# Neighbour lists of a sparse attention kernel: shortlists of two steps first, slots dealt over the partitions, and tiles put on steps by a model of the gathers

## What was changed

Four things change.

- **Two levels of lists.** After each odd step of a unit the winners of two steps (128 a group row) are cut to the 32 best (`shortlist`), in the projection's steps too. The unit's list is then taken from at most four such shortlists (128 wide, where it was 512), and `merge` copies shortlists. `merge` moves behind the next step's first chunk in TensorE's program.
- **Slots dealt.** Within each half of 32, the slot of rank 8r + e goes to place 4e + r. Two instructions write the two halves of `slots_twice`.
- **Steps and units.** `tile_steps` follows a model in which a gather also waits for the sums of the tile four before; up to tile 24 there is at most one tile to a step. The units go from 5 of 8, 4 of 4, 4 of 2 tiles to 4, 6 and 4.
- **Epilogue.** On ScalarE the normalisation stands behind the third chunk of a step instead of the second, the store behind the fourth instead of the third.

```diff
@@ -44,7 +48,7 @@
 
 
 
-UNIT_TILES = (8,) * 5 + (4,) * 4 + (2,) * 4
+UNIT_TILES = (8,) * 4 + (4,) * 6 + (2,) * 4
 CHUNKS = 4
 STEPS = TILES
 ADJ_RING = 5
@@ -52,6 +56,10 @@
 RING = 4
 HEAD = BATCHES // CHUNKS
 GATHER_STEPS = 0.8
+INDEX_LAG = 2.6
+ROWS_LAG = -0.2
+SUMS_LAG = 2.05
+EVEN = 24
 JB = 8
 
 
@@ -83,16 +91,22 @@
 
 def tile_steps(units):
 
-    steps, free = [], 0.0
+
+    steps, summed, free = [], [], 0.0
     for u in units:
-        ready = u.final + 2.6
         for _ in range(u.n):
-            free = max(free, ready) + GATHER_STEPS
-            steps.append(int(free + 0.2))
+            t = len(steps)
+            start = max(free, u.final + INDEX_LAG, summed[t - RING] if t >= RING else 0.0)
+            free = start + GATHER_STEPS
+            step = math.ceil(free + ROWS_LAG)
+            if t >= 2:
+                step = max(step, steps[t - 2] + 1)
+            if t >= 1:
+                step = max(step, steps[t - 1] + (t < EVEN))
             if u.final == STEPS - 1:
-                steps[-1] = max(STEPS, steps[-1])
-    for t in range(2, len(steps)):
-        steps[t] = max(steps[t], steps[t - 2] + 1)
+                step = max(step, STEPS)
+            steps.append(step)
+            summed.append(step + SUMS_LAG)
     return steps
 
 
@@ -150,7 +164,8 @@
         row_bit = sb("row_bit", [P, 2, PAIRS, BITS], I32)
         bit_mask = sb("bit_mask", [P, BITS], I32)
         winners = sb("winners", [P, OCTET, SEGS * 8])
-        merged = sb("merged", [P, OCTET * SEGS * 8])
+        shortlists = sb("shortlists", [P, OCTET // 2, SHORT])
+        remaining = sb("remaining", [P, OCTET // 2 * SHORT])
         slots = sb("slots", [P, SLOTS])
         slots_twice = sb("slots_twice", [P, 2, SLOTS])
         words = sb("words", [P, TILES * PAIRS], I32)
@@ -167,7 +182,7 @@
         result = sb("result", [P, 2, D])
         recip = sb("recip", [P, 2])
         density = sb("density", [P, TILES])
-        full = sb("full", [P, 2, len(units)])
+        full = sb("full", [P, 3, len(units)])
         stats = sb("stats", [P, 2, BLOCK * BATCH, 6])
         mean_var = sb("mean_var", [P, 2, BLOCK * BATCH, 2])
         std = sb("std", [P, 2, BLOCK * BATCH])
@@ -243,6 +258,7 @@
         result_ready = sem("result_ready")
         out_stored = [sem(f"out_stored{i}") for i in range(2)]
         list_order = sem("list_order")
+        shortlisted = sem("shortlisted")
         s1_order = sem("s1_order")
         logits_order = sem("logits_order")
         finish_order = sem("finish_order")
@@ -523,10 +539,10 @@
                     if c == 0:
                         for t in tiles(k - 1):
                             exponents(t)
-                    if c == 1:
+                    if c == 2:
                         for t in tiles(k - 2):
                             normalise(t)
-                    if c == 2:
+                    if c == 3:
                         for t in tiles(k - 3):
                             store(t)
             for q in range(2):
@@ -588,19 +604,19 @@
             def merge(i):
 
                 u = units[i]
-                pe.wait_ge(keys_taken, u.final + 1)
+                pe.wait_ge(shortlisted, (u.final + 1) // 2)
                 if i > 0:
                     pe.wait_ge(index_ready, i)
-                wide = u.n * SEGS * 8
+                wide = u.n // 2 * SHORT
                 for part in range(u.split):
                     last = nc.tensor.matmul(lists_ps[0:u.groups, part * wide:(part + 1) * wide],
                                             ident[:, part * u.groups:(part + 1) * u.groups],
-                                            winners[:, 0:u.n, :].rearrange("p o c -> p (o c)"),
+                                            shortlists[:, 0:u.n // 2, :].rearrange("p o c -> p (o c)"),
                                             start=True, stop=True)
                 last.then_inc(parts_merged, 1)
 
             def turn_slots(i):
-                pe.wait_ge(slots_ready, i + 1)
+                pe.wait_ge(slots_ready, GROUP_COLS * (i + 1))
                 rows = slice(0, units[i].groups)
                 nc.tensor.transpose(lists_ps[:, rows], slots_twice[rows, :, :].rearrange("p a c -> p (a c)"),
                                     ident[rows, rows]).then_inc(slots_turned, 1)
@@ -631,8 +647,6 @@
             pe.wait_ge(scaled_ready, OCTET)
             pe.wait_ge(column_ready, 1)
             for k in range(last_step + 1):
-                if k - 1 in number and units[number[k - 1]].split > 1:
-                    merge(number[k - 1])
                 if k < STEPS:
                     number_columns(k, unit_of_step[k])
                 for c in range(CHUNKS):
@@ -649,6 +663,8 @@
                         spread_s1(0)
                     if c == 0 and k - 2 in number and number[k - 2] < len(units) - 1:
                         turn_slots(number[k - 2])
+                    if c == 0 and k - 1 in number and units[number[k - 1]].split > 1:
+                        merge(number[k - 1])
                     if c == 1:
                         for t in tiles(k - 1):
                             weigh(t)
@@ -760,26 +776,43 @@
                     last = nc.vector.max(winners[:, k - u.first, s * 8:(s + 1) * 8], by_seg[:, s, :])
                 last.then_inc(keys_taken, 1)
 
+            def pick(top, taken, left, order):
+
+                rounds = top.shape[1] // 8
+                for r in range(rounds):
+                    picked = nc.vector.max(top[:, 8 * r:8 * r + 8], taken)
+                    if r < rounds - 1:
+                        order.link(picked)
+                        order.link(nc.vector.match_replace(left, top[:, 8 * r:8 * r + 8], taken, TAKEN))
+                        taken = left
+                return picked
+
+            def shortlist(k, u, order):
+                j = (k - u.first) // 2
+                dve.wait_ge(keys_taken, k + 1)
+                pick(shortlists[:, j, :], winners[:, 2 * j:2 * j + 2, :].rearrange("p o c -> p (o c)"), remaining[:, :],
+                     order).then_inc(shortlisted, 1)
+
             def list_unit(i, order):
                 u = units[i]
                 rows = slice(0, u.groups)
+                pairs = u.n // 2
                 own = winners[:, 0:u.n, :].rearrange("p o c -> p (o c)")
                 top = slots[rows, :]
-                dve.wait_ge(keys_taken, u.final + 1)
+                dve.wait_ge(shortlisted, (u.final + 1) // 2)
                 nc.vector.reduce_max(full[:, 0, i:i + 1], own.rearrange("p (n e) -> p n e", e=8)[:, :, 7], AX)
-                taken, left = own, own
+                nc.vector.reduce_max(full[:, 2, i:i + 1], shortlists[:, 0:pairs, SHORT - 1], AX)
+                taken = shortlists[:, :, :].rearrange("p o c -> p (o c)")
                 if u.split > 1:
                     dve.wait_ge(parts_merged, sum(v.split > 1 for v in units[:i + 1]))
-                    taken, left = lists_ps[rows, :], merged[rows, :]
-                for r in range(SLOTS // 8):
-                    order.link(nc.vector.max(top[:, 8 * r:8 * r + 8], taken))
-                    if r < SLOTS // 8 - 1:
-                        order.link(nc.vector.match_replace(left, top[:, 8 * r:8 * r + 8], taken, TAKEN))
-                        taken = left
+                    taken = lists_ps[rows, 0:OCTET // 2 * SHORT]
+                order.link(pick(top, taken, remaining[rows, :], order))
                 nc.vector.tensor_copy(full[rows, 1, i:i + 1], top[:, SLOTS - 1:SLOTS])
-                nc.vector.tensor_scalar(
-                    slots_twice[rows, :, :], top.rearrange("p (o c) -> p o c", o=1).broadcast_to([u.groups, 2, SLOTS]),
-                    MIDDLE * N, None, ALU.add).then_inc(slots_ready, 1)
+                for g in range(GROUP_COLS):
+                    nc.vector.tensor_scalar(
+                        slots_twice[rows, g, :].rearrange("p (h e r) -> p h r e", h=2, e=SLOT_STEP),
+                        top.rearrange("p (h r e) -> p h r e", h=2, e=SLOT_STEP),
+                        MIDDLE * N, None, ALU.add).then_inc(slots_ready, 1)
 
             def place_unit(i, order):
                 u = units[i]
@@ -923,6 +956,8 @@
                 for t in tiles(k + 1):
                     if t % OCTET == 0 and t > 0:
                         take_s1(t // OCTET)
+                if k < STEPS and (k - unit_of_step[k].first) % 2 == 1:
+                    shortlist(k, unit_of_step[k], listing)
                 if k in number:
                     list_unit(number[k], listing)
                     if k == HEAD - 1:
```

More of the change, by code:

```diff
@@ L1 @@
+import math
 import numpy as np
@@ L21 @@
 SLOTS = P // 2
+SLOT_STEP = 8
+SHORT = 32
 PAIRS = 8
```

## What the kernel has to compute

```python
h = jnp.maximum(_layernorm(x, axis=-1), 0.0)
# the layer, with h as inp, ALPHA = 0.2:
h = inp @ W1 + b1
e = jax.nn.leaky_relu((h @ a1)[:, None] + (h @ a2)[None, :] + b2, ALPHA)
attention = jnp.where(adj > 0, e, jnp.float32(-1000000000000.0))
attention = jax.nn.softmax(attention, axis=1)
h_prime = attention @ h
out = x + jax.nn.elu(h_prime)
```

## Where the time went without the edit

| | before |
|---|---|
| median of 3 runs | 975.36 us |
| the profiled execution, its time | 978.46 us |
| its span | 976.7 us |
| mean granted TensorE clock | 0.854 |
| busy PE / DVE / ACT / POOL | 71% / 53% / 61% / 56% |
| DMA, moved and mean rate | 337.09 MB, 345 GB/s |
| chain that ended last, by engine | DMA 36%, DVE 22%, PE 15%, issue 9%, ACT 9%, POOL 7% |
| its costliest lines | adj_sb<-adj 35%, PE L624 8%, ACT L471 8%, POOL L454 7%, DVE L775 6%, DVE L777 3% and 3% |
| idle of ACT before L471 | 193.4 us, of it 190.7 for the adj loads |
| idle of POOL before L454 | 269.7 us, of it 150.7 issue |

### Its profile

How to read it: one execution, slowest core, us unless ns; L and a number is a source line. 1 busy time by engine, 2 the same in 40 slices (tenths; PEclk the granted TensorE clock), 3 DMA queues, 4 the chain that set the end, 5 groups by cost and what they waited for, 6 DMA issues and landing times.

```text
span 976.7 us, 9893 instructions
## 1 busy us (share of the span) xinstructions
PE 689.6 (71%) x2613; PEld 408.7 (42%) x2654; DVE 514.7 (53%) x1926; ACT 600.4 (61%) x498; POOL 549.2 (56%) x557
## 2 busy tenths in 40 slices
PE   1788786675867687668767768676787777777554
PEld 0555563243533354335434534243353433345343
DVE  8667666332472337322751346463734557777752
ACT  0666565776767667666775666666566666567411
POOL 2111111477637772777167743777777575777762
PEclk9999998786977887778887877998987897898777
DMA  8999999999999999999999999999999999999321
GB/s 300 322 344 362 361 359 361 391 390 373 382 358 394 391 387 371 382 375 367 369 372 392 369 369 356 394 374 359 365 329 375 349 378 364 367 371 373 99 62 47
DMA packets 115336, 337.09 MB, mean 345 GB/s; under 512 B 20084, under 2 KB 37351, under 8 KB 115280
## 3 DMA queue, kind: packets, MB, share of 16 engines
q1 hardware_dynamic: 78928, 277.50, 76.4%
q0 software_dynamic: 27136, 50.57, 15.8%
q10 hardware_dynamic: 9216, 8.39, 2.5%
HBM read 344.85 MB, written 16.81 MB: 370 GB/s over the span
## 4 chain that ended last, share of the span: by engine, by line
DMA 36%; DVE 22%; PE 15%; issue 9%; ACT 9%; POOL 7%; SPq 0%; POOLq 0%; ACTq 0%; DVEq 0%
DMA adj_sb<-adj 35%; PE ps L624 8%; ACT signs L471 8%; POOL gathered L454 7%; DVE slots L775 6%; PE ps L584 4%; DVE winners L760 3%; DVE winners L777 3%; DVE merged L777 3%; PE ps L561 2%; DMA gathered<-table,index 1%; DVE stats L672 1%; DVE exp_out L842 1%; DVE gathered L700 1%; DVE weights L825 0%
## 5 line engine op out<-in xcount | busy, mean ns | idle before, releaser
L454 POOL DMA_INDIRECT gathered<-table,index x512 | 518.3, 1012 | 269.7 <-issue 150.7
L471 ACT ACTIVATE signs<-adj_sb,below 128x2048 bf16<-128x2048 int32 x256 | 508.9, 1999 | 193.4 <-DMA adj_sb<-adj 190.7
L584 PE MATMUL ps<-signs,scaled 128*128 128x512 bf16 (+2 forms) x996 | 289.9, 430 | 211.5 <-ACT signs L471 209.1
L624 PE MATMUL ps<-gathered,weights 128*128 128x258 f32 x1024 | 286.4, 443 | 20.6 <-DVE weights L825 14.6
L624 PEld LDWEIGHTS ps<-gathered,weights 128*128 128x128 f32 x1024 | 229.7, 228 | 87.2 <-DVE weights L825 33.8
L584 PEld LDWEIGHTS ps<-signs,scaled 128*128 128x128 bf16 (+2 forms) x1024 | 94.3, 107 | 371.2 <-ACT signs L471 272.0
L760 DVE MAX8 winners<-ps 128x8 f32<-128x128 f32 x512 | 107.6, 283 | 190.5 <-PE ps L584 190.4
L806 DVE TENSOR_TENSOR logits<-s_spread,gathered 128x64 f32<-128x64 f32 x64 | 14.3, 223 | 168.2 <-DMA gathered<-table,index 167.7
L442 POOL DMA_DIRECT2D table<-gathered x32 | 23.5, 735 | 117.7 <-DVE s_cols L704 117.7
L506 ACT ACTIVATE relu_out<-ps,recip 128x256 f32<-128x256 f32 x64 | 29.9, 468 | 59.3 <-DVE recip L835 59.2
L561 PE MATMUL ps<-w_ext,gathered 128*128 128x258 f32 x256 | 63.9, 393 | 0.4 <-DVE s_cols L704 0.2
(11 more groups left out here) (89 smaller groups left out, 380.8 us busy)
## 6 DMA issues: line engine op xcount, KB each, us to landing
adj_sb<-adj SPq DMA_DIRECT2D x256, 1024.0 KB, 15.2
table<-gathered POOLq DMA_DIRECT2D x32, 257.0 KB, 8.1
x_sb<-x SPq DMA_DIRECT2D x16, 512.0 KB, 12.6
gathered<-table,index POOLq DMA_INDIRECT x512, 5.7
out<-result ACTq DMA_DIRECT2D x64, 128.0 KB, 6.4
w_ext<-L_gnn_W SPq DMA_DIRECT2D x1, 256.0 KB, 3.7
bound<-L_gnn_a SPq DMA_DIRECT2D x2, 128.0 KB, 6.5
w_ext<-L_gnn_b SPq DMA_DIRECT2D x1, 128.0 KB, 4.0
```

Of the source, the lines that this page charges most:

```text
L454: pool.indirect_dma_start(out=gathered[:, t % RING, q, 0:ROW], out_offset=None, in_=table, in_offset=bass.IndirectOffsetOnAxis(ap=index[:, ...
L471: nc.scalar.activation(signs[:, n % SIGN_RING, :, :], adj_sb[:, n % ADJ_RING, :, :], ACT.Sign, bias=below[:, :]).then_inc(signs_done, 1)
L584: last = nc.tensor.matmul(sums[k % 2][rows, cols], scaled[:, at, 0:u.groups], signs[:, n % SIGN_RING, t, cols], start=False, stop=(at == u ...
L624: last = nc.tensor.matmul(out_ps[q], weights[:, q, i, :], gathered[:, t % RING, i, :], start=(i == 0), stop=(i == PAIRS - 1))
```

## Expected

The prediction took the kernel to be bound by the adjacency stream. From 975.4 us it took 3 for the stream and 2.5 for the end, giving about 970 us, range 957 to 979.

## Measured

Change in run time: -3.4%.

The kernel after took 943.62 us (median of 4 runs, 940.63 to 943.75) beside 975.97 us for the kernel before in the same rounds: a ratio of 0.966, 95% interval 0.963 to 0.969, so 32.4 us less. The forecast was 970 us, range 957 to 979.

The account below looks back on a forecast made before the run.

Parts of the forecast that it names:

- The DMA engines are full, the bytes do not change, so the stream has little to gain: Adjacency stream, projection's end to about 900 us: busy share 1.01 at 374 GB/s, so a shorter list mostly frees other engines.
- 3 us on the whole stream: Whole stream: TensorE waits less behind VectorE's cheaper lists; with the later epilogue and dealt slots, 3 us gained.
- The dealt slots: Gather slots: counted only inside the 3 us over the whole stream, together with cheaper lists and the later epilogue.
- The list's saving less the shortlist is 5 us of index time, of which about half stays: End chain: list from some 11 to about 4.3 us, shortlist about 1.9; of 5 us saved, 2.5 kept.
- The later steps make gathers wait for sums, the mechanism named for the slower side: End: gathers of tiles 60 to 62 wait for sums of tiles 56 to 58, about 3.75 us, twice; slower 0.19.
- The 979 us given for that side: Slower case: the 5 us at the end are eaten and 3 us more added, giving 979 us; slower 0.19.

## Review

### Why the prediction was wrong

**The main cause.** The gain is that of the dealt slots. With the deal alone put into the kernel before, the time fell from 975.01 to 947.07 us; with the deal alone taken out of the kernel after, it rose from 943.62 to 973.77 us. A group of eight rows has 64 slots and on average 40 neighbours (counted from the inputs), and for an empty slot no row is moved. In the order of rank the valid slots lay, on average, on partitions 0 to 39 and 64 to 103 of a gather. Take the partitions in sets of eight, four neighbours and the four 32 further on, 16 sets in all, and count the 40873 valid rows of all gathers by sets: in rank order the fullest set has 3818 rows and the emptiest 1939 (mean 2555), dealt as in the change 2782 and 2322. Three placements of the same rows were timed in the otherwise final kernel:

```
placement of the slots                fullest set   fullest block of 8   time       200 to 850 us
dealt within each half of 32            2782 rows      4095 rows        943.62 us    391 GB/s
order of rank                           3818 rows      4096 rows        973.77 us    373 GB/s
dealt over blocks of 8 neighbours       4093 rows      2782 rows        979.94 us    370 GB/s
```

The time follows the fullest set and not the fullest block of neighbours. The traces show where the fours come from: the packets that carry a gather's rows are 16, 1040, 2064, 3088 or 4112 bytes long, which is 1028 bytes for each valid slot of four and 4 bytes for each empty one, and the packets of every length below 4112 are just as many as a count of the fours of neighbouring partitions gives from the inputs (5796 wholly empty fours in rank order, 2150 in either deal). Fours alone do not part the three placements, since the fullest holds 2048 rows in each; and of fours in pairs 4, 8, 16, 32 or 64 partitions apart only those 32 apart do, since at every other distance the fullest pair of the fast placement is as full (4093 to 4096 rows) as that of rank order (4096). The two deals have the same number of packets of each length and lie 36.3 us apart, so it is not the packets either. Whether the two halves of 64 partitions are apart as well these three placements do not show.

The Trainium skill gives just these sets: in "DMA: Bandwidth & Descriptors", section "The descriptor swizzle", a 128-partition transfer hands partitions 0 to 3 and 32 to 35 to one transfer engine, the next fours to the next, and partitions from 64 on to the other eight engines. The page says it of a plain transfer of 1 MiB; that the gathers go the same way agrees with the three placements here.

How the heap slows the stream is argued and not shown: if each load of adj is spread over all sets alike, it is done when its most heavily loaded set is, so rows heaped on a few sets slow every load. What the traces show is that the loads did land later, in the median 14.8 us after their issue in rank order and 14.0 dealt, in the otherwise final kernel. The size fits only roughly: the fullest set has 1036 rows of 1028 bytes more in rank order than dealt, 1.07 MB, and a sixteenth of 391 GB/s is 24.4 GB/s, which gives an estimate of 44 us; 30.2 us were measured. From rank order to blocks of neighbours 275 rows more give 12 us by the same sum; 6.2 us were measured. What within a set is the limit is open: the profile has only the mean of the 16 transfer engines.

**The DMA engines are full, the bytes do not change, so the stream has little to gain: wrong, and this is the step that failed.** The forecast put 3 us on the whole stream for the shorter lists, the later epilogue and the dealt slots together, because the DMA busy share was 1.01 and even where the rate was highest 1.03. The deal alone measured 27.9 us. The busy share was 1.01 at 373 GB/s before and 1.03 at 391 after. It is a mean of 16 engines, and in every kernel here it lay between 1.01 and 1.03 over the stream, whatever the rate. What should have been read is the rate: windows of the kernel before in its stream lay between 334 and 395 GB/s, all with a share near 1.0, so a full share did not mean that the bytes flowed as fast as they could. The bytes stayed the same, and the last chunk still came 42 us sooner.

**The dealt slots were a term without a price of their own.** Their deal alone took the last chunk from 915.4 to 883.4 us. The forecast did not count how many of a gather's slots are empty and where they lie. Of the rest the forecast was near: without the deal the change took 973.77 us beside 976.59 for the kernel before, 2.8 us less, where the whole forecast was 5.5 us less.

**The list's saving less the shortlist is 5 us of index time, of which about half stays: right in kind, smaller in fact.** The last shortlist took 2.4 us (1.9 forecast), the last list 5.1 us (4.3 forecast, 11.1 before), since a MAX8 over 128 took 0.29 us in a chain and not 0.21. The index stood 3.4 us earlier behind the last chunk. With the long lists put back the kernel took 948.23 us, so the shortlists are worth 4.6 us, to within the difference of the rounds.

**The later steps make gathers wait for sums, the mechanism named for the slower side: right in kind.** The forecast had the gathers of tiles 60 to 62 wait twice for sums of 3.75 us. GpSimd waited 51.5 us in all for the sums of the tile four before (14.8 us before the change), but only 0.84 us of it in front of tile 61; the last longer waits, 2.53 and 3.88 us, stood at 823 and 837 us, and from there it issued gathers without a pause and was late. So three tiles, not two, were gathered behind the last list. That adds 8 gathers at 1.3 us, of which the earlier index and a quicker finish give back 6: the end became 3.9 us longer. With the old steps put back the kernel took 938.48 us, 5 us less than with the new ones, although VectorE then waited 143.6 us for gathered rows. The new steps alone in the old kernel made it 984.83 us, beside 976.59. The change as a whole was faster in spite of them. The 979 us given for that side do not add up with the rest of the forecast: 3 us lost at the end and 3 us gained in the stream leave 975, and 979 drops the gain. What the new units and the later epilogue do by themselves was not timed.

### What to carry to other kernels

If a gather skips part of its slots, count the rows that each set of partitions gets (four neighbours and the four 32 further on, here) and deal the valid ones over the sets; here the bulk loads beside it gained 18 GB/s by that. A full DMA share is no proof that a stream is at its limit: compare rates between windows and between kernels. A long wait of an engine that is not the limit, here 222 us of VectorE in the kernel with the deal alone, is worth nothing by itself, and moving work to later steps to remove it can lengthen the end. A chain of dependent instructions is priced by the duration of one record, not by busy time over count.

### What was not expected of the hardware

Beside the gathers the core took 391 GB/s over 650 us and up to 402 in a slice, where 373 had looked like its limit. Permuting the slots of a gather, with the same rows, the same bytes and the same number of packets in the queue (27136), moved the whole kernel by 3.1%, from 973.77 to 943.62 us. An empty slot still costs 4 bytes in a packet. And MAX8 took 0.28 to 0.29 us over 128 elements and 0.68 us over 512, so the list four times narrower took 5.1 us instead of 11.1, a little less than half and not a quarter.
